# Sixteen two-layer transformer items on one core: the first weight wait at its first reader, the column sum turned among the first grams, the scale product on all 128 rows

## What was changed

TensorE's wait for the first weights moves from the top of its program to the first transpose, which reads the identity matrix in them. The scale product uses all 128 rows, so `scale_diag` is set to zero by GpSimd at the start. In the head the transpose of the column sums comes after the first gram group instead of the fourth, and the scale product after the third instead of the fifth; 24 pulses (two matmuls each) stay 24, six of them ahead of the first transpose as before, but none stands any more between the fourth transpose of `A` and the grams, or behind. In the rounds and the tail many places shift by a few slots.

```diff
-            pe.wait_ge(first_loaded, 16)
...
-            def transpose_x(p):
+            def transpose_x(p, first):
+                if first:
+                    pe.wait_ge(first_loaded, 16)
                 pe.wait_ge(pre_xn_ready, p + 1)
...
-                mm(pre_bank[1][:, P:P + HEADS], field("ones")[0:HEADS, :], scale_diag[0:HEADS, :],
-                   start=True, stop=True).then_inc(scale_ready, 1)
+                mm(pre_bank[1][:, P:P + HEADS], field("ones"), scale_diag[:], start=True, stop=True).then_inc(scale_ready, 1)
...
-                        dve.wait_ge(spreads_cleared, 4)
+                        dve.wait_ge(spreads_cleared, 5)
...
-            for t in (idle, v1, Av, U):
+            for t in (idle, scale_diag, v1, Av, U):
...
         HEAD_PE_AT = {
             "before": {
-                "before.x_T": (24,), "before.qkv": (29,), "before.scores": (48,), "before.A_T": (56, 57, 62, 68,),
-                "before.gram": (108, 162, 165, 169, 196, 230,), "before.colsum_T": (196,), "before.scale": (230,),
+                "before.x_T": (39,), "before.qkv": (48,), "before.scores": (63,), "before.A_T": (108, 109, 188, 197,),
+                "before.gram": (221, 229, 230, 231, 232, 233,), "before.colsum_T": (229,), "before.scale": (231,),
             },
             "warm": {
-                "warm.pulse": (3, 4, 14, 15, 17, 18, 36, 42, 43, 44, 45, 53, 85, 86, 101, 106, 217, 219, 220, 233, 235, 237, 238, 239,),
+                "warm.pulse": (6, 8, 9, 21, 22, 37, 44, 52, 57, 75, 78, 82, 90, 91, 110, 114, 115, 116, 137, 150, 185, 187, 188, 189,),
             },
```

The rounds' table of TensorE, and of the tail what the prediction speaks of (VectorE for the last item but one, TensorE for the last item, and its pulses):

```diff
         PE_AT = {
...
-            "before.gram": (70, 73, 75, 76, 77, 78,), "finish.u_E": (2, 7, 14, 20,), "finish.u_turned": (4, 11, 18,),
+            "before.gram": (70, 73, 75, 76, 77, 78,), "finish.u_E": (2, 8, 14, 20,), "finish.u_turned": (4, 11, 16,),
...
-            "second.P_T": (41, 46, 47, 48,), "second.P_v": (50,), "second.out": (51,), "second.xn_T": (60,),
+            "second.P_T": (41, 42, 45, 48,), "second.P_v": (50,), "second.out": (51,), "second.xn_T": (60,),
...
         LAST_DVE_AT = {
...
             "second1": {
-                "second.copy": (91, 92, 100, 109,), "second.max": (94, 103, 113, 114,),
+                "second.copy": (91, 92, 98, 109,), "second.max": (97, 103, 113, 114,),
...
             "finish1": {
-                "finish.u_turned": (89, 90, 94,), "finish.X": (103,), "finish.x1": (103,), "finish.norm": (111,),
+                "finish.u_turned": (89, 90, 94,), "finish.X": (101,), "finish.x1": (103,), "finish.norm": (109,),
...
         LAST_PE_AT = {
...
             "second2": {
-                "second.x_T": (207,), "second.qkv": (208,), "second.scores": (209,),
-                "second.P_T": (227, 229, 230, 231,), "second.P_v": (232,), "second.out": (234,),
+                "second.x_T": (204,), "second.qkv": (208,), "second.scores": (209,),
+                "second.P_T": (226, 227, 228, 229,), "second.P_v": (231,), "second.out": (234,),
...
             "warm": {
-                "warm.pulse": (98, 99, 105, 106, 128, 129, 155, 162, 163, 167, 169, 185, 186, 188, 189, 192, 193, 194, 195, 196, 197, 198, 199, 200, 201, 202, 203, 204, 205, 206, 207, 208, 209, 210, 211, 212, 213, 214, 215, 216, 217, 218, 219, 220, 221, 222, 223, 224, 225, 226, 227, 228, 229, 230, 231, 232, 233, 234, 235, 236,),
+                "warm.pulse": (97, 98, 104, 105, 127, 136, 154, 161, 162, 166, 168, 183, 185, 187, 188, 190, 192, 193, 194, 195, 196, 197, 198, 199, 200, 201, 202, 203, 204, 206, 207, 210, 211, 212, 213, 214, 215, 216, 217, 218, 219, 220, 221, 222, 223, 225, 226, 227, 228, 229, 230, 231, 232, 233, 234, 235, 236, 237, 238, 239,),
```

More of the change, by code:

```diff
@@ L326, in build @@
             "before.A_T": (47, 48, 55, 60,), "before.colsum_T": (65,), "before.scale": (70,),
-            "before.gram": (70, 73, 75, 76, 77, 78,), "finish.u_E": (2, 7, 14, 20,), "finish.u_turned": (4, 11, 18,),
+            "before.gram": (70, 73, 75, 76, 77, 78,), "finish.u_E": (2, 8, 14, 20,), "finish.u_turned": (4, 11, 16,),
             "finish.out": (22,), "finish.xn_T": (27,), "finish.logits": (31,), "finish.up_gate": (39, 50,),
-            "finish.up_linear": (45, 56,), "finish.up_shared": (59,), "finish.hidden_T": (73, 75, 77,),
+            "finish.up_linear": (43, 56,), "finish.up_shared": (59,), "finish.hidden_T": (73, 75, 77,),
@@ L330, in build @@
             "finish.down": (79,), "second.x_T": (3,), "second.qkv": (5,), "second.scores": (9,),
-            "second.P_T": (41, 46, 47, 48,), "second.P_v": (50,), "second.out": (51,), "second.xn_T": (60,),
-            "second.logits": (65,), "second.up": (66, 70, 71,), "second.down": (74, 76, 77,),
+            "second.P_T": (41, 42, 45, 48,), "second.P_v": (50,), "second.out": (51,), "second.xn_T": (60,),
+            "second.logits": (65,), "second.up": (67, 70, 71,), "second.down": (74, 76, 77,),
@@ L333, in build @@
         }
         ACT_AT = {
-            "core.AvT": (6,), "core.Av_kept": (70,), "before.x_T": (13,), "before.q_k": (17,),
-            "before.exp": (28, 33, 40, 41,), "before.A_T": (48, 56, 57, 59,), "finish.u_E": (1, 8, 14,),
+            "core.AvT": (6,), "core.Av_kept": (70,), "before.x_T": (14,), "before.q_k": (17,),
+            "before.exp": (28, 33, 40, 41,), "before.A_T": (48, 54, 57, 59,), "finish.u_E": (1, 8, 14,),
             "finish.xn_T": (28,), "finish.gate_exp": (36,), "finish.tanh": (39, 51, 60,),
-            "finish.hidden_T": (72, 74, 75,), "second.x_T": (4,), "second.k": (4,), "second.exp": (13, 15, 19, 24,),
@@ L339, in build @@
-            "second.P_T": (41, 43, 44, 47,), "second.P_v": (47,), "second.xn_T": (57,), "second.gate_exp": (67,),
-            "second.relu": (67, 68, 69,),
+            "finish.hidden_T": (71, 74, 75,), "second.x_T": (4,), "second.k": (4,), "second.exp": (13, 15, 19, 24,),
+            "second.P_T": (41, 46, 47, 48,), "second.P_v": (48,), "second.xn_T": (58,), "second.gate_exp": (67,),
+            "second.relu": (69, 70, 71,),
         }
         DVE_AT = {
-            "before.norm_stats": (3,), "before.norm": (7,), "before.v": (15,), "before.max": (23, 24, 30, 31,),
@@ L344, in build @@
-            "before.inverse_sum": (33, 34, 47, 53,), "before.colsum": (56, 58, 59, 60,), "before.colmax": (66,),
-            "before.scale": (67,), "before.E_first": (70, 71, 72, 74, 76, 78,), "finish.u_turned": (1, 11, 16,),
+            "before.norm_stats": (3,), "before.norm": (7,), "before.v": (15,), "before.max": (24, 25, 30, 31,),
+            "before.inverse_sum": (33, 34, 47, 48,), "before.colsum": (59, 60, 61, 63,), "before.colmax": (66,),
+            "before.scale": (67,), "before.E_first": (70, 71, 72, 73, 76, 78,), "finish.u_turned": (1, 12, 16,),
@@ L346, in build @@
             "finish.X": (18,), "finish.x1": (19,), "finish.norm": (23,), "finish.logits": (28,),
             "finish.swish": (39, 51, 64,), "finish.linear": (47, 54,), "finish.linear_shared": (64,),
-            "finish.gate_groups": (44,), "finish.gate_experts": (47,), "finish.x2": (79,), "second.norm_stats": (0,),
-            "second.norm": (0,), "second.q_v": (4,), "second.copy": (8, 10, 13, 15,), "second.max": (11, 14, 16, 17,),
-            "second.inverse_sum": (17, 18, 19, 23,), "second.x3": (53,), "second.norm3": (56,),
@@ L351, in build @@
-            "second.logits": (65,), "second.gate": (67,), "second.hidden": (67, 69, 70,), "second.weigh": (71, 74,),
-            "second.sum": (75,), "second.x4": (76,),
+            "finish.gate_groups": (44,), "finish.gate_experts": (47,), "finish.x2": (78,), "second.norm_stats": (0,),
+            "second.norm": (0,), "second.q_v": (4,), "second.copy": (8, 10, 14, 15,), "second.max": (11, 14, 15, 17,),
+            "second.inverse_sum": (17, 18, 19, 23,), "second.x3": (52,), "second.norm3": (56,),
@@ L353, in build @@
+            "second.logits": (66,), "second.gate": (67,), "second.hidden": (67, 69, 70,), "second.weigh": (72, 75,),
+            "second.sum": (75,), "second.x4": (75,),
         }
         POOL_AT = {
-            "second.root_bo": (8,), "second.mask_k": (37,), "before.mask_k": (42,),
-            "second.normalise": (58, 62, 64, 65,), "before.normalise": (59, 60, 68, 77,), "finish.x_bo": (25,),
-            "finish.root": (47,), "finish.combine": (73, 78,), "second.root3": (76,), "second.fill": (19,),
@@ L358, in build @@
-            "before.root": (36,),
+            "second.root_bo": (6,), "second.mask_k": (32,), "before.mask_k": (42,),
+            "second.normalise": (56, 62, 64, 65,), "before.normalise": (59, 60, 68, 69,), "finish.x_bo": (20,),
+            "finish.root": (52,), "finish.combine": (73, 78,), "second.root3": (76,), "second.fill": (17,),
+            "before.root": (37,),
         }
@@ L371, in build @@
             "before": {
-                "before.x_T": (229,), "before.q_k": (232,), "before.exp": (234, 235, 236, 237,),
-                "before.A_T": (236, 237, 238, 239,),
```

(88 more changed lines are left out.)

## The computation

```python
def _iterative_inv(mat, n_iter=6):
    I = jnp.eye(mat.shape[-1], dtype=mat.dtype)
    K = mat
    scale = 1.0 / jnp.max(jnp.sum(K, axis=-2), axis=-1)[..., None, None]
    V = scale * jnp.swapaxes(K, -1, -2)
    for _ in range(n_iter):
        KV = K @ V
        V = 0.25 * V @ (13.0 * I - KV @ (15.0 * I - KV @ (7.0 * I - KV)))
    return V

x = x + _L0_xattn_ref(_layernorm(x), ctx, ctx, ...)   # uses _iterative_inv
x = x + _L0_ffn_ref(_layernorm(x), ...)
x = x + _L1_xattn_ref(_layernorm(x), ctx, ctx, mask, ...)
x = x + _L1_ffn_ref(_layernorm(x), ...)
```

## Where the time went without the edit

| what | value |
|---|---|
| median of three runs | 1129.47 us |
| profiled execution, its time and its span | 1130.38 us, span 1128.6 us |
| TensorE busy, share of the span | 1095.8 us, 97% |
| VectorE, ScalarE, GpSimd busy | 828.5, 714.4, 289.2 us |
| TensorE in the chain that ended last | 92% of the span |
| granted clock, 0:15, 15:20, 20:25, 25:30, 30:40 us | 1.00, 0.57, 0.50, 0.90, 1.00 |
| granted clock, 1065:1070, 1070:1075, 1100:1105 us | 0.70, 0.61, 0.66 |
| granted clock, 60 to 1060 us, all stretches asked | 1.00 |
| TensorE's listed waits, 36 to 1050 us | 0.6 us for `F`, 0.5 us for `xn` |

### Profiler output for the unedited kernel

The page is one execution under the profiler, slowest core; times in us unless marked ns, Lnnn a source line. Parts: engine busy times, 40 slices in busy tenths (PEclk is TensorE's granted clock), DMA queues, the critical chain, the costliest instruction groups (busy, mean ns, idle before and its releaser), DMA issues.

```text
span 1128.6 us, 30010 instructions
## 1 busy us (share of the span) xinstructions
PE 1095.8 (97%) x10824; PEld 998.6 (88%) x10824; DVE 828.5 (73%) x2448; ACT 714.4 (63%) x2194; POOL 289.2 (26%) x394
## 2 busy tenths in 40 slices
PE   6999999999999999999999999999999999999786
PEld 5898989899898989989898998989899898998666
DVE  2566677777787877778777787878778787876565
ACT  3666585674848567484866749486574948656423
POOL 2101221231323123132312313131231313222231
PEclk8999999999999999999999999999999999999998
DMA  4000000000000000000000000000000000000000
GB/s 154 8 2 11 1 11 2 15 1 5 8 2 10 0 12 0 5 8 2 10 0 12 0 5 8 2 10 0 12 0 5 8 2 5 0 9 1 6 4 3
DMA packets 14154, 10.14 MB, mean 9 GB/s; under 512 B 3616, under 2 KB 13856, under 8 KB 13984
## 3 DMA queue, kind: packets, MB, share of 16 engines
q1 hardware_dynamic: 14112, 9.57, 2.7%
HBM read 8.52 MB, written 1.05 MB: 8 GB/s over the span
## 4 chain that ended last, share of the span: by engine, by line
PE 92%; DVE 4%; ACT 2%; POOL 1%; issue 0%; DMA 0%; POOLq 0%; SPq 0%; DVEq 0%; ACTq 0%
PE core_bank L585 26%; PE core_bank L583 25%; PE layer_bank L595 7%; PE pre_bank L658 5%; PE layer_bank L726 3%; PE layer_bank L835 3%; PE layer_bank L738 3%; PE layer_bank L822 2%; PE pre_bank L633 2%; PE layer_bank L744 2%; PE layer_bank L805 2%; PE pre_bank L794 1%; PE layer_bank L622 1%; PE layer_bank L719 1%; ACT P L906 1%; ACT A L906 1%
## 5 line engine op out<-in xcount | busy, mean ns | idle before, releaser
L585 PEld LDWEIGHTS core_bank<-F,EE 128*128 128x128 f32 x2560 | 314.3, 191 | 50.7 <-issue 40.6
L585 PE MATMUL core_bank<-F,EE 128*128 128x128 f32 x2560 | 343.5, 277 | 0.6 <-DVE F L1022 0.6
L583 PE MATMUL core_bank<-E_work 128*128 128x128 f32 x2048 | 265.6, 276 | 0.0
L583 PEld LDWEIGHTS core_bank<-E_work 128*128 128x128 f32 x2048 | 246.9, 192 | 10.9 <-issue 10.8
L896 ACT ACTIVATE EE<-core_bank 128x512 f32<-128x512 f32 x320 | 190.8, 608 | 86.4 <-PE core_bank L583 85.2
L1022 DVE SCALAR_TENSOR_TENSOR F<-E_work,core_bank 128x512 f32<-128x512 f32 x256 | 170.9, 682 | 66.9 <-ACT EE L896 62.8
L900 ACT ACTIVATE E_work<-core_bank 128x512 f32<-128x512 f32 x256 | 150.2, 615 | 66.3 <-PE core_bank L585 65.8
L1332 POOL TENSOR_TENSOR A<-A,rinv 128x512 f32<-128x512 f32 x64 | 66.0, 1042 | 176.7 <-DVE rinv L1058 176.7
L906 ACT ACTIVATE P<-S,negmax 128x128 f32<-128x128 f32 x256 | 99.2, 397 | 5.1 <-DVE negmax L1254 5.1
L1310 POOL TENSOR_TENSOR rstd_q<-mv_q,const_eps 128x1 f32<-128x1 f32 x16 | 3.1, 191 | 322.5 <-DVE mv_q L1030 322.5
L1085 DVE SCALAR_TENSOR_TENSOR E_first<-pre_bank,neg_scale,packed 128x128 f32<-128x128 f32 x244 | 71.1, 344 | 3.8 <-PE pre_bank L658 3.5
(11 more groups left out here) (205 smaller groups left out, 2078.6 us busy)
## 6 DMA issues: line engine op xcount, KB each, us to landing
packed<-weights_dram SPq DMA_DIRECT2D x1, 3577.0 KB, 14.0
x_pre<-x_dram SPq DMA_DIRECT2D x16, 64.0 KB, 1.8
ctxT_pre<-ctxT_dram SPq DMA_DIRECT2D x16, 64.0 KB, 1.7
x_post<-x_dram SPq DMA_DIRECT2D x16, 64.0 KB, 1.8
ctxT_post<-ctxT_dram SPq DMA_DIRECT2D x16, 64.0 KB, 1.8
out_dram<-x SPq DMA_DIRECT2D x16, 64.0 KB, 1.6
packed<-weights_dram SPq DMA_DIRECT2D x1, 387.0 KB, 3.3
mask_post<-mask_dram SPq DMA_DIRECT2D x16, 16.0 KB, 1.7
```

The costliest lines, as they stand in the source:

```text
L583: last = mm(out, src[:, hd, :], src[:, hd, :], start=True, stop=True)
L585: last = mm(out, EE[:, hd, :], F[:, hd, :], start=True, stop=True)
```

## Timing with the edit

Run time stayed within half a per cent, down by 0.26%.

The changed kernel takes 1127.63 us, the median of ten runs (1125.62 to 1129.02), against 1130.58 us (1129.02 to 1132.55) for the kernel before, also the median of ten. The ratio is 0.9974, with an interval of 0.9965 to 0.9984: faster, by 0.26%, about half of what was forecast.

A forecast was written before the change was run, and what follows sets the result against it. TensorE, busy without a break, was taken to bound the rounds, so only the ends counted: 5.1 us less in the head and 0.3 us in the tail, 5.4 us less in all, giving 1124.1 us, range 1121.3 to 1127.8.

The forecast's parts named there:

- Moving pieces by a few slots in the rounds should change nothing: Rounds: TensorE is busy without a break, its listed waits 1.1 us in all, so shifts there cost 0.
- The forecast's own way to a slower kernel: Rounds: a new wait at TensorE's earlier transposes of P, 0.6 us in each of 14 rounds, 8 us more; slower: 0.06.
- All 128 rows and the new memset cost 0.1 us: Scale product on all rows and zeroing its operand: 0.1 us more, off the chain.
- The wait for the first weights, 2.45 us: Head: with the wait moved, pulses run during the load and the first transpose starts near 4.6 us, 2.45 us less.
- The order of the grams, 24.8 us for the first `E_first`: Head: E_first needs three gram groups, column transpose and scale product from 20.55 us, so starts at 24.8 instead of 29.93 us.
- The tail, 0.3 us less: Tail: two maxima leave the chain to X0T, 1.1 us less; pulses behind the last item's transpose add 0.8 us.

## Review

### Why the prediction was right in its direction and wrong in its sum

The main cause first. The change holds three gains worth about 9.2 us together (the scale product on all rows 3.8 us, TensorE's first wait 2.4 us, the head's order 2.5 us), and its new places in the rounds, most of it VectorE's order, give 4.7 us of them back. With the head's order and all code changed but the rounds and the tail as before, the kernel took 1121.75 us against 1130.91 us; with the rounds' tables changed too, 1126.46 us; the whole change takes 1127.63 us. The forecast was 5.4 us less, nearly all of it from the head, with nothing from the rounds; 2.95 us less were measured. The forecast gave a chance of 0.80 to a kernel more than 0.3% faster; 0.26% is less.

| step | median | next to the row above |
|---|---|---|
| before | 1130.4 to 1130.9 us | |
| scale product on 128 rows | 1126.66 us | -3.8 us |
| and TensorE's first wait moved | 1124.29 us | -2.4 us |
| and the head's new order | 1121.75 us | -2.5 us |
| and the rounds' new tables | 1126.46 us | +4.7 us |
| and the tail's new tables | 1127.63 us | +1.2 us, within the scatter |

The kernel with the product alone was timed on another chip than the three behind it, and the traces give smaller steps in the head: the first `E_first` came at 29.32 us with the product alone, at 27.88 us with the wait moved too and at 26.39 us with the head's new order, so 1.4 and 1.5 us. The sizes of these two steps are known to about 1 us.

**"Moving pieces by a few slots in the rounds should change nothing": failed, and it is the step that carries the miss.** The forecast took a TensorE that shows hardly any wait for one with room to spare. In fact the transpose of `xn_q` (the normalised input of the stage `second`) was just in time: before, its operand was ready at 600.23 us and it started at 600.51 us. VectorE makes that operand behind a row of other pieces: the weighing of the expert outputs, their sum, `x2` and its statistics. The new table of VectorE (not among the tables shown with the change) moves the fourth group of `E_first` products from slot 74 to 73 and the weighings from 71 and 74 to 72 and 75, so the first weighing comes behind one more group and the second behind the fourth. There the grams of the fourth group are not made yet: VectorE waited 1.08 us for them in each of 14 rounds, and the second weighing waited along. It also moves the sum `x2` ahead of the last `E_first` product and its copy, which then stand between `x2` and its statistics. Counted from the four matmuls ahead of the transpose, `xn_q` was ready 0.66 us behind their start instead of 0.27 us. TensorE then stood 0.25 us longer ahead of the transpose, and about 0.1 us behind it, in each round. With the first point alone put back the kernel took 1123.62 us and the 0.25 us were gone, the 0.1 us not. With both points put back and all else of the change kept, the kernel took 1122.64 us, 5.0 us less than the whole change, and the round fell from 66.27 to 65.92 us. The forecast's own way to a slower kernel had the right shape, some tenths of a us in each round, but named another wait, the transposes of `P`, of which the traces list none in the rounds.

**"All 128 rows and the new memset cost 0.1 us": failed.** The step looked at what the larger product adds and not at what the small one costs among large ones. On 16 rows the product held up both the start of its own matmuls and that of the grams behind it: 1.31 us from the group ahead to the grams, against 1.04 us on 128 rows. Made alone, this edit took the round from 66.16 to 65.85 us and the kernel from 1130.42 to 1126.66 us. The Trainium skill says in TensorEngine Tiling (Array Packing), Tiling Modes, that "Changing tiling mode (not just tile) drains the TensorE". If a product on 16 rows runs in another mode than one on 128, that rule has TensorE drained on the way in and on the way out, and the traces agree in this: about 0.1 us more from the group ahead to the product and 0.2 us more from it to the grams, none of it listed as idle time. That 16 rows mean another tiling mode, and that a drain is what costs the time, no run here shows; the runs show the cost and that it goes with the rows.

**The wait for the first weights, 2.45 us: right for the transpose, too much for what hangs on it.** The transpose started at 4.68 us instead of 7.28 us. With the wait and the product changed and every table as before, the transpose of the first `Av_next` came at 32.68 us, 2.06 us earlier than before and 1.44 us earlier than with the product alone, and the kernel took 1124.29 us, 2.4 us less than with the product alone. Part of the 2.45 us is lost on the way: in the changed kernel the score products behind the transpose took about 0.9 us more than before.

**The order of the grams, 24.8 us for the first `E_first`: the mechanism was right, two sizes were off.** The forecast took the scale, which every `E_first` waits for, to be made behind the third of six gram groups instead of behind the fifth. `E_first` came at 25.67 us, 4.26 us earlier and not 5.1; in the other executions with the same head it came at 25.14 to 26.39 us, so a single trace is good to about 1 us here. Grams, column sum and scale product took 2.91 us, less than the 4.2 us reckoned, since the granted clock was back at 1.00 from 22 us on. But the grams began at 22.76 and not at 20.55 us: the two pairs of score products took about 2.1 us instead of 1.2 (they ran at half speed, see below), and pulses stood in the way of the last two transposes of `A`. Eight of them ahead of the third took 3.32 us, where its operand was ready at 18.02 us and it began at 20.59 us. Not all of this reached the grams, as the fourth group was ready only at 19.90 us: from there to the end of the fourth copy 2.81 us passed, against 1.80 us before (21.16 to 22.96 us), so about 1 us. The forecast had treated the pulses between the transposes as free. This is read from the two traces; no run changed the pulses alone.

**The tail, 0.3 us less: not confirmed.** One of the two maxima did leave the chain to X0T, and X0T came 0.65 us earlier behind the last transpose of `Av_next` in all three kernels with the new order, where 1.1 us were forecast. The timed difference with the tail's tables put back is 1.2 us the other way, inside the scatter of both kernels, and the traces from the last `Av_next` to the last sum (128.1 to 129.8 us with the new order, 128.2 to 129.0 us with the old) differ by where the clock fell: in the profiled execution of the changed kernel it was 0.76 and 0.56 in 1110 to 1120 us, where the last up products took 1.91 us for 8 matmuls; in the one with VectorE's one point put back it was 1.00 there. What the tail's order is worth stays open.

The stated range, 1121.3 to 1127.8 us, held the time only at its upper edge, since two misses of about 4 to 5 us, one each way, nearly cancelled. That was luck, and so in part was the direction: without the 3.8 us of the scale product, which the forecast did not know of, the changed kernel would by this sum have taken about 1131.4 us, an estimate, and not been faster.

### What to carry to other kernels

A small product among large ones is not cheap because it is small: look at the time from the group ahead to the group behind, and try it on all rows with zeros in the rest. An engine that never waits in the profile may still have an operand that comes a quarter of a us ahead of need, so for each change of order on another engine ask which chain ends at which reader, and with what slack. A piece moved one slot up can come due before its operand is there, and then everything behind it in that engine's order waits too. When a change has many parts, time the parts: here each of the two largest effects was bigger than the whole.

### What the runs showed of the hardware that was not expected

- A product of 16 rows and 16 columns between products of 128 rows cost 0.27 to 0.28 us more than the same on 128 rows (1.31 against 1.03 to 1.04 us over three groups), although its own two matmuls take only 268 ns each against 222 ns at the median.
- The granted clock reads 1.00 from 5 to 14 us in the changed kernel, yet ten pulse matmuls took 2.27 us from 11.58 us on, 227 ns each; in the kernel before, ten of them took 1.28 us from 9.26 us on, 128 ns each. TensorE had been busy for 4.57 of the 5 us from 5 to 10 us before, and for 3.52 after. The durations say half speed, 1.2 GHz, though the column says full. The Trainium skill has in TensorE: Matmul & The Clock Gate, What's actually happening, that "the default state is throttled, and activity releases the throttle"; the durations agree with a throttle not yet released at 11.58 us, in spite of the pulses that now run up to 4.0 us, and the column does not.
- Pulses meant to keep the clock up have a price as well as a gain: 16 matmuls, most of them at a granted clock of 0.50, held a ready transpose for 2.6 us, of which about 1 us reached the grams; the grams behind them ran at 1.00 and took about 1.3 us less than reckoned at the low clock. Whether the pulses pay was not measured.
